# Statistics of the projected rows one half-pair earlier, and the second biases in four transfers

**Profiler page.** The page is one execution under the profiler, slowest core; times in us unless marked ns, Lnnn a source line. Parts: engine busy times, 40 slices in busy tenths (PEclk is TensorE's granted clock), DMA queues, the critical chain, the costliest instruction groups (busy, mean ns, idle before and its releaser), DMA issues.

```text
span 1071.8 us, 19339 instructions
## 1 busy us (share of the span) xinstructions
PE 986.2 (92%) x5965; PEld 564.1 (53%) x5965; DVE 746.9 (70%) x1359; ACT 620.8 (58%) x1009; POOL 775.6 (72%) x574
## 2 busy tenths in 40 slices
PE   4699999999998999989998999899989999887895
PEld 3345555545554555545554555455545544457894
DVE  3876666677776686768767877668676867437774
ACT  5456555756565655755576656565656546545563
POOL 5568687777788668876788678866877677646664
PEclk9899999999999999999999999999999989899998
DMA  4234355443565345534543364344643432266782
GB/s 143 60 110 134 105 168 144 124 122 106 150 183 155 98 115 160 151 100 131 164 147 98 103 185 136 100 121 146 182 118 110 135 100 62 81 166 190 206 228 81
DMA packets 116971, 142.49 MB, mean 133 GB/s; under 512 B 40182, under 2 KB 92154, under 8 KB 116872
## 3 DMA queue, kind: packets, MB, share of 16 engines
q1 hardware_dynamic: 113576, 132.79, 43.9%
q0 software_dynamic: 3296, 8.46, 2.1%
HBM read 44.56 MB, written 63.52 MB: 101 GB/s over the span
## 4 chain that ended last, share of the span: by engine, by line
PE 59%; DVE 18%; issue 8%; ACT 5%; POOL 4%; SPq 4%; DMA 3%; POOLq 0%; ACTq 0%; DVEq 0%
PE bank L1284 17%; PE st_ps L1269 6%; PE bank L1309 5%; DVE mxp L973 5%; PE mx_ps L1242 4%; PE bank L1299 4%; PE st_ps L1273 4%; PE st_ps L1271 4%; DVE qk_lo L965 4%; PE st_ps L1267 2%; PE bank L1207 2%; PE bank L1209 2%; PE bank L1208 2%; DVE qk_lo L964 2%; ACT probs L769 2%
## 5 line engine op out<-in xcount | busy, mean ns | idle before, releaser
L973 DVE TENSOR_REDUCE mxp<-mx_ps 128x2 fp32r<-128x1024 f32 x254 | 310.1, 1221 | 212.0 <-PE mx_ps L1242 212.0
L769 ACT ACTIVATE probs<-st_ps 128x1024 f32<-128x1024 f32 x256 | 262.0, 1023 | 264.1 <-PE st_ps L1273 264.1
L574 POOL TENSOR_TENSOR psums<-probs 128x1024 f32<-128x1024 f32 x128 | 315.3, 2463 | 131.9 <-PE bank L1299 121.6
L1284 PE MATMUL bank<-probs,vals 128*64 128x512 f32 x1024 | 256.9, 624 | 0.0
L563 POOL TENSOR_TENSOR qk<-rope_c,rope_w 128x1024 f32<-128x1024 f32 x64 | 151.5, 2367 | 26.4 <-DMA rope_w<-rope_s 20.5
L1242 PE MATMUL mx_ps<-qk_hi 64*128 64x512 f32 x508 | 104.4, 405 | 31.1 <-DVE mxp L973 25.4
L1269 PE MATMUL st_ps<-qk_hi,qk_lo 64*128 64x512 f32 x512 | 121.8, 471 | 9.6 <-ACT probs L769 9.6
L1284 PEld LDWEIGHTS bank<-probs,vals 128*64 128x64 f32 x1024 | 63.5, 139 | 113.9 <-issue 110.6
L581 POOL TENSOR_TENSOR onorm<-osb,rden 128x512 f32<-128x512 f32 x63 | 81.4, 1293 | 43.7 <-PE bank L1309 43.7
L957 DVE TENSOR_TENSOR rope_s<-bank,cs 128x512 f32<-128x512 f32 x126 | 86.3, 685 | 29.8 <-PE bank L1209 26.6
L1273 PE MATMUL st_ps<-qk_hi 64*128 64x512 f32 x512 | 102.1, 394 | 0.0
(11 more groups left out here) (195 smaller groups left out, 1551.8 us busy)
## 6 DMA issues: line engine op xcount, KB each, us to landing
rows<-fill SPq DMA_DIRECT2D x271, 194.0 KB, 2.8
rope_w<-rope_s SPq DMA_DIRECT2D x256, 128.0 KB, 2.3
rden<-rden_row SPq DMA_DIRECT2D x126, 128.0 KB
vals<-in_w1x SPq DMA_DIRECT2D x39, 259.0 KB, 3.0
rows_in<-rows SPq DMA_DIRECT2D x39, 194.0 KB, 2.9
xraw<-in_x SPq DMA_DIRECT2D x8, 256.0 KB, 3.3
xq<-in_x SPq DMA_DIRECT2D x8, 256.0 KB, 4.4
w2s<-in_w2t SPq DMA_DIRECT2D x8, 256.0 KB, 3.3
```

The source lines that it names most:

```text
L574: g.tensor_tensor(psums[:, half, :, :], probs[:, n % 2, 2 * half, :, :], probs[:, n % 2, 2 * half + 1, :, :], ALU.add).then_inc(pool_sum, 1)
L769: a.activation(probs[:, n % 2, kt, :, :], st_ps[:, :, :], ACT.Exp, scale=SCALE).then_inc(exp_done, 1)
L973: v.tensor_reduce(mxp[:, j % 2, qt, 0:P:DH], ps[:, :, :], AX.X, ALU.max).then_inc(max_read, 1)
L1284: ins = t_.matmul(o_ps[halves(h), :], vals[:, b % 2, kt, c0:c0 + DH], probs[:, n % 2, kt, h, :], start=(kt == 0), stop=(kt == KT - 1))
```

**Timings so far.**

| what | value |
|---|---|
| median of the timed runs | 1070.36 us |
| the profiled execution's own time / its span | 1073.5 us / 1071.8 us |
| TensorE, VectorE, ScalarE, GpSimd busy | 92%, 70%, 58%, 72% of the span |
| mean granted clock of TensorE | 0.979 |
| GpSimd waits for `mv` before L585 | 32.0 us in 7 times |
| TensorE waits for the maximum before L1242 | 25.4 us in 18 times |
| the eight operations of `stats_a`, first batch | 0.87 us from 208.12, 0.38 us from 209.02 |
| the second biases, issued at 859.8 us | 4.8 us to landing |

**Reference program.**

```python
# x: (8, 512, 128); 16 heads of 64; 8 experts of 128 -> 512 -> 128
x = x + layernorm(attention(layernorm(x)))      # attention: layernorm, qkv, rope, softmax, project out
x = x + layernorm(experts(layernorm(x)))

# inside experts(), on the flattened tokens (4096)
e = argmax(x @ centroids.T)                     # one expert for each token
alpha = sigmoid(affinity of e)
h = relu(layernorm(x, ln_g[e], ln_b[e]) @ w1[e].T + b1[e])
y = x + h @ w2[e].T + b2[e]                     # b2 are the second biases
out = alpha * y + (1 - alpha) * x
```

**Patch.**

`stats_a(b - 1)` is called by VectorE in stage 3 of pair q = 3 and no longer in stage 1 of pair q = 4; it stays behind the maximum of its stage. What GpSimd and ScalarE do with the statistics stays where it was. The second biases, one transfer of 512 KB at pair 57, become four of two experts each, at pairs 57, 58, 59 and 60, and the wait for them counts 12 transfers in place of 9.

```diff
-                if n == 57:
+                if 57 <= n < 61:
                     sp.wait_ge(av_done, 7 * NP)
-                    sp.dma_start(b2s[:, :, :], b2.rearrange("(o e) d -> o e d", o=1).to_broadcast([P, E, D])).then_inc(s_ew, 16)
+                    es = slice(2 * (n - 57), 2 * (n - 56))
+                    sp.dma_start(b2s[:, es, :], b2[es].rearrange("(o e) d -> o e d", o=1).to_broadcast([P, 2, D])).then_inc(s_ew, 16)
...
                     if kt == 2 and q == 2 and 0 <= b and b + 2 < B:
                         stats_x(b + 2)
-                    if kt == 1 and q == 4 and 0 <= b - 1 < B:
+                    if kt == 3 and q == 3 and 0 <= b - 1 < B:
                         stats_a(b - 1)
                     if kt == 1 and q == 5 and 0 <= b - 1 < B:
                         stats_s(b - 1)
...
-                        pe.wait_ge(s_ew, 16 * 9)
+                        pe.wait_ge(s_ew, 16 * 12)
```

**Predicted.** It took TensorE to bound the kernel; seven batches at 3.2 us give 22.4, plus 1 to 2, less something for the last batch, so 21.5 us off: 1049 us, range 1043 to 1062.

**Outcome.** New time over old: 0.9749, so faster.

The changed kernel took 1043.90 us, the median of four runs (1041.75 to 1045.85), against 1070.38 us for the kernel before in the same session: a ratio of 0.9749, 95% interval 0.9734 to 0.9764. That is 26.5 us less. The profiled execution took 1044.2 us, its span is 1042.5 us; the mean granted clock is 0.989 (0.979 before).

A forecast was written before the change was run, and what follows sets the result against it.

The forecast's parts named there:

- The chain from GpSimd's wait to the low parts: GpSimd's 4.6 us wait delays its next-pair sum into VectorE's second low part (2.75 us); TensorE then idles 2.35 us.
- The size of the gain in the late pair: The pair after the one taking the statistics should shrink from 17.50 to about 14.3 us, 3.2 us each.
- The pair of the statistics itself: TensorE loses about 0.36 us in this pair; some comes back, 1 to 2 us over all batches.
- The last batch: It has no projections in the late pair and may give less than the 3.2 us of the others.
- The statistics in their new place: Two stages earlier, their 1.25 us on VectorE fit its 2.00 us idle before the next maximum and cost nothing.
- The second biases: Splitting them in four should be worth nothing: one early transfer of 4.8 us that nobody waits for.
- The way to a slower kernel: GpSimd's sum starts ahead of the low parts in the statistics pair too, paying 3.2 us twice: about 1085 us; slower 0.04.

**Why the time fell by 26.5 us, and where the prediction was right and wrong.**

**The cause.** The kernel fell from 1070.38 to 1043.90 us mainly because GpSimd no longer waits about 4.6 us in the pair of the statistics and so begins its difference early in the pair after it, 3.96 us into the pair rather than 6.72. The difference then no longer runs beside VectorE's first low part (0.79 us instead of 1.34), and VectorE's second low part starts ahead of GpSimd's sum of probabilities rather than behind it (0.55 us instead of 2.75). With the changed kernel but GpSimd kept busy for 4.3 us in the old gap, the time was 1071.31 us, no gain at all, though VectorE's order was the new one. With the statistics in their old place and GpSimd converting them behind its sum, the late pairs fell to 13.2 us as well, and the kernel took 1056.67 us.

**The chain from GpSimd's wait to the low parts: right in its ends, wrong in one link.** The forecast led from the wait, through a late GpSimd, to two engines that hold each other up, a late maximum and an idle TensorE, and those are in the traces. It also named the difference as one of the two operations that would leave the low parts alone. But it had the sum of GpSimd start late, just ahead of the second low part. The sum is not late: it starts 7.99 to 8.02 us into each of the six late pairs in the kernel before and in the kernel after, when TensorE releases it. What was late is the difference. It overlapped the first low part, which then took 1.34 us instead of 0.79; that moved the second low part from 7.82 to 8.35 us into the pair, behind the start of the sum (222.50 against 222.15), and it took until 225.25, the sum until 224.82. So a delay of half a microsecond became one of 2.7. After the change the low part starts 0.20 us ahead of the sum (221.75, 221.95) and runs in 0.55 us, and the sum takes 2.60 us, where sums that run by themselves take 2.37 to 2.40: what little is lost falls on GpSimd, which had idled 3.04 us ahead of it. The Trainium skill, on the page "SBUF — State Buffer", section "SBUF: two separate sides", describes an exclusive lock on a port pair of VectorE and GpSimd, among others for a VectorE operation with two inputs in SBUF against one of GpSimd that reads SBUF, as these are: whichever starts first keeps it for its whole instruction, and the other "fully blocks". By that rule the second low part would wait for the end of the sum, as it did here (2.75 us against 0.55).

**The size of the gain in the late pair: near in total, by two errors that cancel.** The forecast took 3.2 us for each late pair (the pair behind that of the statistics), from 17.50 down to 14.3. In six batches the pairs gave 20.3 us, or 3.4 each. But 17.50 was the longest of them (the mean is 16.6), and the floor is 13.25, not 14.3: the window read as an ordinary pair, 185.60 to 199.90, began a microsecond ahead of it. A collision at full clock costs 2.6 us (15.84 less 13.25, the clock at 1.00). Six make 15.5 of the 20.3 us; the other 4.7 are clock, which was below 1.00 in four of these six pairs (0.90 in the first) and at 1.00 in all of them after.

**The pair of the statistics itself: too small.** 1 to 2 us were forecast for all batches. The pairs went from 14.3 to 13.8 or 13.6, which is 3.1 us in six. With GpSimd kept late and VectorE's new order they stayed at 13.85 mostly, so this part comes from VectorE's order. ScalarE no longer waits for scale and bias (4.9 us in seven times before, none after), and TensorE's wait for ScalarE at the next pair fell from 4.2 us to 0.3.

**The last batch: the term that missed most.** The forecast of 21.5 us is less than seven times 3.2 plus 1 to 2, so it left 0.3 to 1.3 us for the last batch. In the two profiles the six pairs 57 to 62 gave 7.8 us, of which the late pair itself (61) gave 3.25. A part of that is the execution that was profiled: it took 1073.5 us, against a median of 1070.38. With the transfer split alone, which left the time as it was (a profiled execution of 1070.97 us), the same pairs took 84.6 us against 80.0 after the change: 4.6 us, about 1.5 in each of the pairs 57, 61 and 62. In pair 61 that is the collision, at a clock of 1.00 in both. In 57 and 62 TensorE idled as long in the one kernel as in the other (1.8 and 1.7 us); what differs is the clock, 0.89 and 0.88 against 1.00. The forecast had no term for clock in pairs that the change does not touch. That the median gain is 26.5 us and not 21.5 comes mostly from here and from the pair of the statistics. How much of it a run gets is not fixed: with the statistics moved alone, pair 62 took 14.26 us at a clock of 0.89, 1.5 us more than with the full change, and the median was 1047.51 us.

**The statistics in their new place: right.** They were said to cost nothing. They run in idle time (0.81 us of the 2.00 are left), and the pair q = 3 is 13.25 us long before and after.

**The second biases: right as far as shown.** They were forecast to be worth nothing. With the transfer split alone the kernel took 1071.20 us, ratio 0.9996 (0.9980 to 1.0012). With the statistics moved alone the ratio was 0.9770 (0.9747 to 0.9794), which overlaps that of the full change, 0.9749 (0.9734 to 0.9764); a part of 2 or 3 us that the split has only beside the moved statistics is not ruled out.

**The way to a slower kernel: it did not come, by a fifth of a microsecond.** It was that the sum would start ahead of the low part in the pair of the statistics too. In the first batch the low part starts at 207.92 and the sum at 208.13. In the last batch the collision did come: in pair 60 the second low part takes 2.74 us, and the pair is 14.64 us long, against 14.62 in the kernel before, where it took 0.55. It is not free: with GpSimd kept late, where the same low part took 0.55 us, the pair was 13.91 us long. So the collision ate the 0.7 us that the move gave there.

**What to carry to other kernels.**

An engine with idle time can still be late where it matters. When two engines slow each other down in one recurring place, compare the start times of their operations, counted from the start of the stage, with those in a place where they do not meet. The operation that takes long need not be the late one, nor the one that it runs beside: here the sum was on time, and the late one was a difference that stretched the operation before. Follow the late one back to its last wait; that wait, here a pair earlier, is the thing to remove. Ask of every early wait in a list what stands behind it, and move either the producer ahead or the consumer behind the work that others need.

Take the floor of a stage from several instances and cut windows at the first instruction of a stage, not by eye.

**What the runs showed of the hardware.**

- The same collision leads to pairs of different length. In the kernel with GpSimd kept late, the low parts took 1.33 and 2.74 us in all six pairs q = 5, yet the pairs were 15.84, 16.58, 17.88, 17.86, 17.86 and 15.82 us long. The difference is the clock: 1.00 in the first, 0.86 in the third.
- One stall of the same length can be followed by either level. In pair 57 TensorE idled 1.51 us before and 1.49 us after; behind it the value products took 3.68 us in the one, the time of 1.2 GHz, and 1.94 us in the other, that of 2.4 GHz:

```profile
859.63 0.80 PE L1242 MATMUL mx_ps<-qk_hi 64*128 64x512 f32 x2 [1.51 <-DVE mxp L973]
860.36 3.68 PE L1284 MATMUL bank<-probs,vals 128*64 128x512 f32 x8
```

```profile
835.49 0.50 PE L1243 MATMUL mx_ps<-qk_hi 64*128 64x512 f32 x2 [1.49 <-DVE mxp L974]
835.92 1.94 PE L1285 MATMUL bank<-probs,vals 128*64 128x512 f32 x8
```

  The Trainium skill, on the page "TensorE: Matmul & The Clock Gate", section "What's actually happening", says that the window in which activity is looked at is free-running and so makes the result differ from run to run. These rows are in line with that; no run here tells it apart from another cause. In the six profiles pair 57 took 16.13 to 16.71 us in the three kernels that have the late pairs, and 14.65 or 14.66 us in the three that do not, so chance alone is not shown.
- A collision need not cost 2.6 us. In the pairs q = 1 of batches 2 to 6 of the changed kernel the second low part takes 2.76 us as well, and the pair is 14.4 us long, 1.1 us above 13.25; TensorE idles 0.89 us there, against 2.35. No statistics stand there between the low part and the next maximum (they take 1.25 us in q = 5); that this makes the difference was not tested.
- A quarter of a microsecond decides whether two operations meet. In the kernel before four of these five pairs were the same, but in batch 5 the low parts began 0.25 us earlier, the second of them 7.79 us into the pair and so ahead of the sum at 8.01: it took 0.55 us, and the pair 13.22. In the others it began at 8.04, behind the sum at 8.00. That is what remains of this cause in the changed kernel; removing it was not tried.
